# Weight pieces rounded two to a quad, a tile's shift ahead of the next tile's moments, and first pieces partly behind x tiles 9 to 12

## The edit

The tables `MOM_AT`, `ROUND_AT`, `TURN_AT` and `PEAK1_AT` of the second half's tiles, and the two calls that make the columns, move one group later. Pieces 4 to 7 are issued behind x tiles 9 to 12 and not ahead of tile 8, and their sums come two groups later; the sum of tokens X1 then waits for 4 sums, X6 for 6 and X7 for 8. `shift(a - 1)` is issued ahead of the four `bn_stats` of tile a, and not behind the first. The pieces from the seventh on are rounded at two fixed places of every quad of 7 groups (one in quads 0 and 7), and no longer every 3.75 groups.

```diff
@@ -218,7 +218,7 @@
 
 
 NSOON, NKEYS, NEARLY = 8, 16, 28
-SUM_AT = [first(0, SQ) + 5 + 2 * p for p in range(NSOON)]
+SUM_AT = [first(0, SQ) + 5 + 2 * p + (2 if p >= 4 else 0) for p in range(NSOON)]
 SUM_AT += [first(0, SK) + 18 + 5 * p for p in range(NKEYS - NSOON)]
 SUM_AT += [first(0, SV) + 2 + (9 * p) // 2 for p in range(NEARLY - NKEYS)]
 SUM_AT += [first(1, SQ) + 3 + 2 * p for p in range(32 - NEARLY)]
@@ -226,7 +226,8 @@
 WS_AT = first(1, SQ) + WS_SLOT
 NDVE = 4
 QUANT_AT = [first(1, SQ) + 12 + 3 * k for k in range(6)]
-QUANT_AT += [first(1, SK) + 3 + (k - 6) * 15 // 4 for k in range(6, 32)]
+QUANT_AT += [first(1, SK) + 7 * r + (5, 7)[i] for r in range(14)
+             for i in range(1 if r in (0, 7) else 2)]
 PIECES_AT = {}
 for _p, _n in enumerate(SUM_AT + QUANT_AT):
     PIECES_AT[_n] = _p
@@ -240,7 +241,8 @@
 QUAD = [(0, 0), (8, 1), (0, 1), (8, 0)]
 J_ORDER = (1, 0, 2, 3)
 
-FACTOR_AT = {n + 1: k for n, k in QUANTISED.items()}
+FACTOR_AT = {n + (2 if k >= 6 and n % 7 == (first(1, SK) + 1) % 7 else 1): k
+             for n, k in QUANTISED.items()}
 
 X1, X6, X7 = range(3)
 TOKENS_AT = {first(0, SQ) + 20 + q: (0, q // 4, q % 4) for q in range(12)}
@@ -273,10 +275,10 @@
 ROW_MAX_AT = {at(h, 2 * NQ - 1, (4, 7)[b]): (h, b) for h in range(2) for b in range(2)}
 EXP_AT = {at(h, 2 * NQ - 1, (6, 7)[b]): (h, b) for h in range(2) for b in range(2)}
 PEAK0_AT = {6 + 2 * k: k for k in range(8)}
-MOM_AT = {10 + (5 * k) // 2: 8 + k for k in range(8)}
-ROUND_AT = {11 + (5 * k) // 2: 8 + k for k in range(8)}
-TURN_AT = {13 + (5 * k) // 2: 8 + k for k in range(8)}
-PEAK1_AT = {12 + (5 * k) // 2: 8 + k for k in range(8)}
+MOM_AT = {11 + (5 * k) // 2: 8 + k for k in range(8)}
+ROUND_AT = {12 + (5 * k) // 2: 8 + k for k in range(8)}
+TURN_AT = {14 + (5 * k) // 2: 8 + k for k in range(8)}
+PEAK1_AT = {13 + (5 * k) // 2: 8 + k for k in range(8)}
 
 
 _sums = [(m, k) for m in (4, 3, 1, 6, 7) for k in range(4)]
@@ -782,10 +784,12 @@
         x_load(0)
         for a in range(1, 8):
             x_load(a)
-        for p in range(NSOON):
+        for p in range(4):
             piece_load(p)
         for a in range(8, 16):
             x_load(a)
+            if 9 <= a < 13:
+                piece_load(a - 5)
 
 
         for n in range(first(0, SQ) + 20, first(0, SO)):
@@ -1152,6 +1156,8 @@
 
     def vector_prog(e):
         def moments(a):
+            if 2 <= a < 8 and a != 4:
+                shift(a - 1)
             for c in range(4):
                 if a < 2 and c == 0:
                     e.wait_ge(d_xh[a], 16)
@@ -1159,8 +1165,6 @@
                     e.wait_ge(d_x[a % 8], 16 * (a // 8 + 1))
                 e.bn_stats(stats[:, a % 4, c * 6:(c + 1) * 6],
                            xsub(a)[:, c * 512:(c + 1) * 512]).then_inc(v_st, 1)
-                if c == 0 and 2 <= a < 8 and a != 4:
-                    shift(a - 1)
             e.wait_ge(v_st, 5 * a + 4)
             e.bn_aggr(mv[:, a, :], stats[:, a % 4, :]).then_inc(v_st, 1)
 
@@ -1227,7 +1231,7 @@
             if h == 0:
                 e.wait_ge(v_xt, 8)
                 e.wait_ge(a_xt, 8)
-                e.wait_ge(a_wa, 8)
+                e.wait_ge(a_wa, {X1: 4, X6: 6, X7: 8}[which])
             else:
                 e.wait_ge(d_as[which], 32)
                 for key in d_xl:
@@ -1531,9 +1535,9 @@
                 peak(PEAK1_AT[n])
             if n in TURN_AT:
                 turned_tokens(TURN_AT[n])
-            if n == 28:
+            if n == 29:
                 columns()
-            if n == 30:
+            if n == 31:
                 factor_columns()
             if n == WS_AT + 1:
                 weight_scale()
```

## The computation

```python
def _layernorm(x, axis=-1, eps=1e-5):
    m = jnp.mean(x, axis=axis, keepdims=True)
    v = jnp.var(x, axis=axis, keepdims=True)
    return (x - m) / jnp.sqrt(v + eps)
# attention over the 16 heads of one token, HD = 128
q = apply_rope((xn @ wq.T).reshape(b, s, H, HD), inv_freq)
k = apply_rope((xn @ wk.T).reshape(b, s, H, HD), inv_freq)
v = (xn @ wv.T).reshape(b, s, H, HD)
scores = jnp.einsum('bshd,bstd->bsht', q, k) / jnp.sqrt(jnp.float32(HD))
attn = jnp.einsum('bsht,bstd->bshd', softmax(scores), v).reshape(b, s, HIDDEN) @ wo.T
# feed-forward with ternary weights and 8-bit activations
w_scale = jnp.maximum(jnp.mean(jnp.abs(weight)), 1e-06)
w_quant = jnp.clip(_ste_round(weight / w_scale), -1.0, 1.0)
a_scale = jnp.clip(jnp.max(jnp.abs(xn), axis=-1, keepdims=True), 1e-08, None)
x_quant = jnp.clip(_ste_round(xn * (Q_MAX / a_scale)), -Q_MAX, Q_MAX)
y = jnp.einsum('bsi,oi->bso', x_quant, w_quant) * (w_scale * (a_scale / Q_MAX))
out = x + attn + y          # x: (2, 8192, 2048), all weights 2048 x 2048
```

## Baseline

| before | |
|---|---|
| time, median of 2 runs | 1139.26 us (1137.92 to 1140.61) |
| the profiled execution's own time | 1138.77 us |
| its span on the slowest core, core 5 | 1137.2 us |
| spans of cores 0 to 7 | 1128.1, 1135.7, 1135.2, 1128.3, 1130.5, 1137.2, 1128.6, 1134.9 us |
| TensorE busy, share of the span | 1095.2 us, 96% |
| VectorE, ScalarE, GpSimd busy | 64%, 45%, 31% |
| the same 29 us stretch, 62 to 91 us: TensorE busy and granted clock, core 5 | 21.80 us, 0.91 |
| the same stretch, core 0 | 27.80 us, 1.00 |
| TensorE's wait for GpSimd's rounded tiles, core 5 and core 0 | 7.2 us, 2.4 us |
| TensorE's waits in all from 480 to 720 us, core 5 | 3.2 us |

### One profiled run, no edit

The page is one execution under the profiler, slowest core; times in us unless marked ns, Lnnn a source line. Parts: engine busy times, 40 slices in busy tenths (PEclk is TensorE's granted clock), DMA queues, the critical chain, the costliest instruction groups (busy, mean ns, idle before and its releaser), DMA issues.

```text
span 1137.2 us, 20188 instructions; the slowest of 8 cores (1128.1 to 1137.2 us)
## 1 busy us (share of the span) xinstructions
PE 1095.2 (96%) x5790; PEld 525.8 (46%) x5790; DVE 729.6 (64%) x1155; ACT 506.1 (45%) x1116; POOL 349.2 (31%) x400
## 2 busy tenths in 40 slices
PE   3898999999999999999999999999999999999997
PEld 2444544444444555544444444555544444444443
DVE  4548885444544568787766765777887455556854
ACT  4648541222224776844544536999710023342000
POOL 0002321211112333321211104656534454432543
PEclk9998999999999999999999999999999999999999
DMA  9898768786777776579999989755346789543542
GB/s 252 185 257 212 171 148 150 148 167 111 155 161 171 184 170 152 124 127 210 197 199 218 197 156 236 188 119 112 102 140 208 213 198 216 78 134 96 171 159 93
DMA packets 74074, 190.19 MB, mean 167 GB/s; under 512 B 8944, under 2 KB 16112, under 8 KB 71152
## 3 DMA queue, kind: packets, MB, share of 16 engines
q0 software_dynamic: 27648, 67.12, 38.2%
q1 hardware_dynamic: 45024, 118.54, 32.9%
q10 hardware_dynamic: 1296, 3.24, 0.7%
HBM read 225.54 MB, written 30.44 MB: 225 GB/s over the span
## 4 chain that ended last, share of the span: by engine, by line
PE 87%; DMA 6%; DVE 3%; issue 2%; ACT 1%; SPq 0%; POOL 0%; DVEq 0%; ACTq 0%; POOLq 0%
PE mm L944 36%; PE mm L1003 14%; PE sc L1003 9%; PE mm L1053 5%; PE sc L1053 5%; DMA KV<-x 5%; PE tr L1003 4%; PE av L1003 4%; PE tr L1053 3%; PE av L1053 2%; PE av L1106 1%; PE tr L1093 1%; PE sc L1078 1%; DMA R<-a 1%; DVE R L1438 1%
## 5 line engine op out<-in xcount | busy, mean ns | idle before, releaser
L944 PE MATMUL mm<-R,W 128*128 128x512 bf16 x2048 | 456.6, 380 | 1.1 <-DMA R<-a 0.7
L944 PEld LDWEIGHTS mm<-R,W 128*128 128x128 f16 x2048 | 197.5, 98 | 227.2 <-issue 4.5
L1003 PE MATMUL mm<-R,W 128*128 128x512 bf16 x544 | 122.0, 379 | 1.0 <-ACT E L1659 1.0
L1729 ACT ACTIVATE G<-sc,nmax 128x128 f16<-128x128 f32 x256 | 90.6, 366 | 39.7 <-DVE nmax L1368 39.7
L1858 POOL TENSOR_TENSOR G<-G,rsum 128x512 f16<-128x512 f16 x64 | 66.3, 1036 | 134.8 <-DVE rsum L1377 134.7
L1890 POOL TENSOR_TENSOR KV<-KV,G 128x512 f32<-128x512 f32 x51 | 67.0, 1313 | 98.0 <-DVE G L1480 70.5
L1003 PE MATMUL sc<-R,W 128*128 128x512 bf16 x408 | 92.1, 379 | 0.0
L1003 PEld LDWEIGHTS mm<-R,W 128*128 128x128 f16 x544 | 53.0, 98 | 64.3 <-issue 1.3
L1841 POOL DMA_DIRECT2D W<-wv x54 | 28.5, 528 | 152.4 <-PE mm L1003 57.5
L1053 PE MATMUL mm<-R,W 128*128 128x512 bf16 x320 | 72.3, 379 | 0.0
L1705 ACT ACTIVATE G<-G,consts 128x512 f32<-128x512 f32 x48 | 34.6, 722 | 75.7 <-DVE G L1404 75.7
(11 more groups left out here) (191 smaller groups left out, 1645.6 us busy)
## 6 DMA issues: line engine op xcount, KB each, us to landing
W<-wq POOLq DMA_DIRECT2D x32, 512.0 KB, 7.6
W<-wo POOLq DMA_DIRECT2D x32, 512.0 KB, 7.2
G<-wf SPq DMA_DIRECT2D x29, 512.0 KB, 6.3
KV<-x SPq DMA_DIRECT2D x14, 1024.0 KB, 16.7
W<-wfq SPq DMA_DIRECT2D x28, 512.0 KB, 4.2
W<-wv POOLq DMA_DIRECT2D x54, 256.0 KB, 6.5
W<-wk POOLq DMA_DIRECT2D x52, 256.0 KB, 6.7
KV<-xr SPq DMA_DIRECT2D x52, 256.0 KB, 4.4
```

What stands on the lines that cost most here:

```text
L944: m = e.matmul(mm[mm_bank(n)][:], wt, mov, start=(c == 0), stop=(c == KC - 1))
L1003: last_ = e.matmul(bank, factor(h, r, kind)[:, c * 128:(c + 1) * 128], mov, start=(c == 0 and m in (1, 2, 5)), stop=(c == 7), skip_group_c ...
L1729: m = e.activation(Abuf[b % 3][:, j * 128:(j + 1) * 128], sc[b % 2][:, j * 128:(j + 1) * 128], AF.Exp, bias=nmax[:, n % 4, j:j + 1], accum ...
```

## Measured

Slower: a run takes 0.71% more time than it did.

The change made the kernel slower. The ratio of the time after to the time before is 1.0071, with a 95% interval of 1.0055 to 1.0087, some 8 us. The medians are 1150.72 us after (43 runs) and 1143.16 us before (42 runs). In some runs, here and in the experiments, a whole die ran at a low clock, and since medians include such runs and ratios leave them out, a ratio can differ from that of the two medians beside it. In the profiled execution, whose time was 1146.94 us, four cores spanned 1143 to 1145 us and four 1127 to 1130 us.

What follows compares the result with a forecast made beforehand. TensorE was taken to bound the kernel, standing still for x tile 8. Terms of 7.2 + 3 + 0.5 = 10.7 us on the slowest core took 1139.3 to about 1128.5 us, 8 times in 10 between 1124.5 and 1134 us.

Steps and rivals of the forecast that it cites:

- What bounds the kernel: Whole kernel: TensorE bounds it and waits 7.2 us on core 5 for x tile 8, behind eight weight pieces.
- Rounding two pieces to a quad: Rounding of weight pieces: moves work TensorE hardly waits for, largest such wait 2.3 us; counted 0, give or take 1.5 us.
- I take the whole wait away, on every core: At x tile 8: the tile lands some 8 us sooner, its transposes come later, so the 7.2 us wait goes.
- some 3 us of clock: Behind the tile 8 wait: TensorE's fallen clock comes back, about 2 to 4 us, entered as 3 us.
- The shift ahead of the moments: At the 5.5 us of waits for normalised tiles: earlier shift gains 0.5 us, as tile 7 gives most back.
- The way in which it would end slower: Among x tiles: pieces 4 to 7 land late, ScalarE's evictions hold TensorE, paired rounding delays weight sums; about 1144 us.

## Afterwards

### Why the prediction was wrong

It forecast 1128.5 us, 10.7 us less than before, with 1124.5 to 1134 us as its range, and the kernel became about 8 us slower.

- **What bounds the kernel.** The prediction had TensorE standing still for x tile 8, because eight weight pieces lay ahead of its load. That was right. The 5.5 to 8.7 us that four cores waited for that tile are gone on all cores, and the load of the tile took 8.5 us after (core 2) against 19.7 us before (core 5), 11 us less where some 8 us were forecast.
- **Rounding two pieces to a quad, "I count it as 0, give or take 1.5 us".** This step failed. It took its bound from TensorE's wait of 2.3 us for VectorE, but that wait lies behind 820 us, in the feed-forward products, where no piece is rounded. And it left out the one queue on which SyncE issues the pieces, the stores, the rows and the attention rows, which the first output products need. The main cause of the loss is that the last two stores of rounded weights came right ahead of the first load of attention rows, while the output weights were loading: on the four cores that ended last (1143 to 1145 us, the others 1127 to 1130 us) the load took 19 to 21 us, against 12 us on such cores before, TensorE waited 7.5 to 9.4 us for it, and the first 16 matmuls behind it took 5.85 us and not 3.61 us (core 2). With those two stores moved behind the load, and nothing else of the change touched, the waits were 0 to 3.4 us and the ratio to before 1.0007 (0.9985 to 1.0029) and not 1.0071. With the old rounding (every 3.75 groups) and the rest of the change the ratio was 0.9974 (0.9960 to 0.9987). With the paired rounding alone, one run took 1148.13 us beside 1139.52 us.
- **A share of the loss is not settled.** With the stores moved, or with only the last four pieces rounded 2 or 3 groups earlier (0.9994, 0.9964 to 1.0025), the kernel stood 0.2 to 0.3% above the one with the old rounding. The intervals overlap, the first barely, so this further price of the paired rounding is likely and not shown. ScalarE copies the key and value products behind its rounding passes, and these wait for pieces; but such waits are no mark of the paired rounding. On core 2 after, a pass waited 5.80 us for a piece, the next 1.01 us, and TensorE 3.6 us in one go near 569 us. With the old rounding and the rest of the change a pass on core 7 waited 7.69 us, and TensorE 4.3 us in all from 480 to 670 us, where the kernel before has no such wait. With the paired rounding alone only one core of eight had one (4.3 us). Why these waits come is open.

ScalarE after, core 2, around that wait (start, us, line, operation, and in brackets its idle time before and for what):

```profile
564.66 1.24 ACT L1694 ACTIVATE BA<-BA,consts,wsc 128x1024 f32<-128x1024 f32 x1 [5.80 <-DMA BA<-wf]
...
568.20 1.24 ACT L1694 ACTIVATE G<-G,consts,wsc 128x1024 f32<-128x1024 f32 x1 [1.01 <-DMA G<-wf]
569.35 0.58 ACT L1663 ACTIVATE E<-mm 128x512 f32<-128x512 f32 x1
```

- **"I take the whole wait away, on every core", 7.2 us and some 3 us of clock.** The wait for tile 8 went, but with the old rounding and the rest of the change the kernel gained only 0.26%, about 3 us. The term counted the wait that goes and none that comes in its place, and in that run two kinds came. With pieces 4 to 7 between the tiles, the load of tile 13 took 32.2 us on core 5, and TensorE waited 2.5 to 4.1 us for a rounded tile on three cores; the four tiles that were issued from 85 us on took a median of 7.3 us before. And the two slowest cores, 6 and 7 (1135.1 and 1139.0 us), waited 3.7 and 4.3 us for ScalarE's copies, while cores 0, 3 and 4, with little of either, spanned 1128.1 to 1128.7 us.
- **The shift ahead of the moments, 0.5 us.** TensorE's waits for normalised tiles were 20.9 us before and 20.4 us after in the mean of the eight cores, and single cores changed by -2.0 to +0.8 us. No run had the shift alone, so a gain of this size is neither shown nor excluded.
- **The way in which it would end slower, 1144 us.** It had pieces 4 to 7 landing late among the x tiles, ScalarE standing in front of them and so holding TensorE, and VectorE's weight sums delayed in every quad. The pieces did land late, 17.2 to 28.4 us after their issue on core 2, but from 30 to 160 us TensorE waited there for ScalarE only 3.8 us, for normalised tiles, and on no core over 0.6 us for ScalarE's copies out of the matmul banks. ScalarE's waits for pieces came some 500 us later, at the second reading of the weight. The attention rows were not in it. That its 1144 us points the way the result went is luck.

Order mattered in one place and not in another, and three runs show it. In the kernel before, with the two stores issued later, the row loads went out 13.7 us ahead of the attention rows (core 2), everything had landed before these were issued, and they took 10.0 us. With the change's rounding and the row loads behind the stores, only 4.8 us ahead of the attention rows, these took 20.9 us (core 4). With the stores behind the attention rows and the row loads 7.5 us ahead they took 15.0 us (core 6). This fits a simple reading: what counts is what still has to move on that queue when the load is issued. It is not the whole of it. In the kernel after, the same stores stood ahead of the load on all eight cores, and it took 11.0 to 12.2 us on the four cores that came to it before 672 us. Coming late does not do it alone either, since with the stores moved behind it a load issued at 678.64 us took 12.7 us. What the late cores meet in addition was not tested.

### What to carry to other kernels

When work is moved to even the load of a compute engine, list the transfers that it triggers and look at what stands behind them on the same queue: 256 KB of stores ahead of a load were worth some 4 to 9 us on the cores that came to it late (19 to 21 us to its landing against 12 to 15 us), and it was a load that TensorE was about to need. Put a transfer with a near deadline ahead of those that nobody waits for soon, and test it alone; here that took two stores and brought back most of what a new table of 26 places had lost (a ratio of 1.0007 and not 1.0071). Issuing transfers between others to bring one of them forward delays the last of them, so the gain is read at the last one and not at the first: tile 8 came in 9.3 us and tile 13 in 32.2 us in the run with the old rounding.

### What the runs showed of the hardware

The time of a small store varies with what moves beside it. Two stores of 128 KB landed 14.4 us after their issue (median) on core 2 after, with two loads of output weights under way; 8.0 us on core 3 of the same kernel; and 19.3 us where they were issued right behind the 1 MB load of attention rows (core 6). In the kernel before one landed in 2.6 us (core 5, issued after 669 us). The Trainium skill, "DMA: Bandwidth & Descriptors", section "Queues, rings and completion order", says that each DMA engine takes turns between its queues by packets. That agrees with a queue of small stores being held up by another with large loads; that packets are the unit is not shown by any run here.

Busy DMA engines can move less. From 676 to 690 us, with the DMA engines busy for 0.99 to 1.05 of the time on every core, the eight cores moved 195 to 214 GB/s after (mean 207) and 210 to 240 GB/s before (mean 227). Seven of them moved less, cores 2 and 3 most of all together: 195 and 200 GB/s against 224 and 240. Why was not tested, and the cores do not stand at the same work in that window before and after.

One core of each pair paid. In the profiled executions of before and after, cores 0 and 1, 2 and 3, 4 and 5, 6 and 7 had one good and one late core each (before: 1, 2, 5 and 7 late; after: 0, 2, 5 and 6), and after the change only the late ones waited over 0.6 us for the attention rows. What the two share was not measured.
